# Each quad of half-precision x loaded as two transfers, one for each pair of images, issued one step apart

### Which function is being tuned?

```python
out = relu(conv2d_same(x, w1, b1))        # x: 16 x 16 x 512 x 512, float32
x = conv2d_same(out, w2, b2) + x
x_left = jnp.pad(x[..., :W - 1], ((0, 0), (0, 0), (0, 0), (1, 0)))
xc = x - x_left
In_max = jnp.abs(xc).max()                # over all images, rows and channels
x1 = part_quant1(xc, In_max, BIT, en=1)   # lsb is a power of two made from In_max
...                                       # fit of image 0's blocks on two base channels -> rr
return rr + x_left
```

### Which lines change?

The one transfer of a quad becomes two. The first, of the first pair's two images, is issued at the turn of GpSimd's loop where the whole was issued, the second, of the other pair's two images, one turn later. Both stand ahead of their turn's difference and both make the same two waits for the ring's slot. Readers of a quad (TensorE and VectorE) wait for both, as the count that they wait for is doubled by `LOADS`.

```diff
-LOADS = 1
+LOADS = 2
...
-        def load_quad(quad):
+        def load_quad(quad, q):
...
             row = X0 + TILE * quad.tile
-            of = p.x[row:row + TILE, :, 2 * quad.group:2 * quad.group + 2]
-            pool.dma_start(quad_x(quad), of.rearrange("r c q i w -> (r c) (q i) w")).then_inc(bx_in[quad.n % XG], 16)
+            of = p.x[row:row + TILE, :, 2 * quad.group + q]
+            pool.dma_start(quad_x(quad)[:, 2 * q:2 * q + 2, :], of.rearrange("r c i w -> (r c) i w")
+                           ).then_inc(bx_in[quad.n % XG], 16)
...
-            if t in plan.quad_at:
-                load_quad(plan.quad_at[t])
+            for q in range(LOADS):
+                if t - q in plan.quad_at:
+                    load_quad(plan.quad_at[t - q], q)
```

### Where does the old version spend its time?

One profiled execution on the slowest core, in us unless ns is written; L12 is line 12 of the kernel. 1 busy time (PEld: TensorE's weight loads), 2 busy tenths in 40 slices (PEclk: granted clock), 3 DMA queues, 4 the chain that ended last, 5 costly groups with the idle time before them and its releaser, 6 DMA issues.

```text
span 1813.4 us, 78537 instructions; the slowest of 8 cores (1794.7 to 1813.4 us)
## 1 busy us (share of the span) xinstructions
PE 1687.3 (93%) x35788; PEld 730.4 (40%) x35788; DVE 1563.7 (86%) x1001; ACT 1320.8 (73%) x1364; POOL 1360.5 (75%) x882
## 2 busy tenths in 40 slices
PE   7888999999999999999999999999999899989795
PEld 3443444443344434433444333333334344444343
DVE  5875899979897998879897997898888789989896
ACT  5553888887888888887888777777778856756563
POOL 1322889998889979988998877787788457677486
PEclk8998999999999999999999999999999999999998
DMA  6885877668666867587666998898986358777674
GB/s 201 232 210 103 135 109 105 92 103 146 102 94 102 147 102 107 87 131 128 105 95 103 189 190 165 156 191 172 184 147 93 130 162 305 254 261 250 208 258 153
DMA packets 184863, 281.34 MB, mean 155 GB/s; under 512 B 14640, under 2 KB 145872, under 8 KB 184528
## 3 DMA queue, kind: packets, MB, share of 16 engines
q0 software_dynamic: 122496, 121.65, 46.9%
q1 hardware_dynamic: 61760, 154.61, 26.2%
q10 hardware_dynamic: 272, 0.00, 0.0%
HBM read 349.47 MB, written 48.39 MB: 219 GB/s over the span
## 4 chain that ended last, share of the span: by engine, by line
PE 75%; DVE 9%; issue 7%; ACT 4%; POOL 2%; DMA 1%; SPq 1%; another core or an unknown queue 0%; DVEq 0%; POOLq 0%; ACTq 0%
PE P L1082 75%; DVE xl_a L1314 2%; DVE hl_a L1324 1%; DVE maxes_a L1343 1%; DVE most_e_a L1319 1%; POOL ot_a L920 1%; ACT y_a L1035 1%; POOL early_a L909 1%; DVE yt_a L1338 1%; ACT hh_a L1029 1%; DMA bsum_a<-in_brows 1%; ACT hh_a L1025 1%; DMA xy_a<-in_own 1%; DVE most_d_a L1357 0%; ACT P L992 0%
## 5 line engine op out<-in xcount | busy, mean ns | idle before, releaser
L1082 PE MATMUL P<-x_a,w_a 64*32 64x512 f16 (+1 forms) x14736 | 1225.9, 382 | 28.6 <-issue 20.3
L1082 PE MATMUL P<-hh_a,w_a 64*64 64x512 f16 (+1 forms) x10944 | 1135.9, 382 | 18.2 <-issue 13.3
L943 POOL TENSOR_TENSOR early_a<-y_a 128x1024 f16<-128x1024 f16 x456 | 860.5, 1897 | 191.6 <-ACT y_a L1035 149.8
L1082 PEld LDWEIGHTS P<-hh_a,w_a 64*64 64x64 f16 (+1 forms) x10944 | 412.0, 98 | 676.3 <-issue 240.2
L1035 ACT ACTIVATE y_a<-P,bias_a 128x1024 f16<-128x1024 f32 x456 | 509.9, 1118 | 239.2 <-PE P L1082 237.7
L1357 DVE TENSOR_REDUCE most_d_a<-early_a 128x1 f32<-128x2048 f16 x228 | 519.8, 2280 | 96.9 <-POOL early_a L943 96.3
L1349 DVE TENSOR_REDUCE most_x_a<-x_a 128x1 f32<-128x2048 f16 x232 | 527.7, 2275 | 0.0
L1082 PEld LDWEIGHTS P<-x_a,w_a 64*32 64x32 f16 (+1 forms) x14736 | 472.0, 97 | 96.0 <-issue 44.3
L1029 ACT ACTIVATE hh_a<-P,bias_a 128x1024 f16<-128x1024 f32 x400 | 442.6, 1106 | 14.0 <-PE P L1082 14.0
L909 POOL TENSOR_TENSOR early_a<-yt_a 128x1024 f32<-128x1024 f32 x64 | 121.8, 1904 | 230.5 <-DVE yt_a L1338 118.4
L1082 PE MATMUL P<-hh_a,wh_a 64*32 64x512 f16 (+1 forms) x1656 | 255.1, 384 | 24.7 <-ACT P L992 16.7
(11 more groups left out here) (108 smaller groups left out, 1165.8 us busy)
## 6 DMA issues: line engine op xcount, KB each, us to landing
x_a<-in_x POOLq DMA_DIRECT2D x232, 512.0 KB, 6.4
xt_a<-in_x SPq DMA_DIRECT2D x72, 512.0 KB, 6.9
xy_a<-in_own SPq DMA_DIRECT2D x64, 512.0 KB, 7.3
out<-ot_a SPq DMA_DIRECT2D x64, 512.0 KB, 5.7
rt_a<-rr_scratch SPq DMA_DIRECT2D x40, 512.0 KB, 7.7
y_scratch<-yt_a SPq DMA_DIRECT2D x16, 512.0 KB, 8.7
ot_a<-y_scratch SPq DMA_DIRECT2D x16, 512.0 KB, 8.8
rr_scratch<-xt_a SPq DMA_DIRECT2D x64, 64.0 KB, 5.9
```

Of the source, the lines that this page charges most:

```text
L943: nc.gpsimd.tensor_tensor(out=d16[:, u.m % DC, :, :], in0=y[:, :, 1:W + 1], in1=y[:, :, 0:W], op=ALU.subtract).then_inc(bd_done, 1)
L1082: mm = nc.tensor.matmul(P[to, :], kernel[rows, :], src[rows, :], start=first, stop=last, skip_group_check=True)
```

### What were the times without the change?

| | before |
|---|---|
| median of 3 runs | 1820.34 us |
| the profiled execution's own time | 1815.24 us |
| its span (slowest core; all cores 1794.7 to 1813.4) | 1813.4 us |
| TensorE busy | 1687.3 us (93%) |
| VectorE busy | 1563.7 us (86%) |
| GpSimd busy | 1360.5 us (75%) |
| ScalarE busy | 1320.8 us (73%) |
| chain that ended last: TensorE, VectorE, issue, ScalarE, GpSimd | 75%, 9%, 7%, 4%, 2% |
| software queue, the quads: packets, MB, share of 16 DMA engines | 122496, 121.65, 46.9% |
| quad transfer, issue to landing, median | 6.4 us |

### What was predicted before the run?

TensorE was taken to set the sweep's pace, GpSimd close behind. A mostly fixed second issue would use GpSimd's slack, costing 5 to 20 or 20 to 60 us; the likeliest sum was +16 us, 1836 us, range 1815 to 1866 us.

### Did it help?

Run time went up by 1.4%.

| | before | after |
|---|---|---|
| median of 5 runs | 1817.81 us | 1843.85 us |
| ratio, 95% interval | 1 | 1.0135 (1.0109 to 1.016) |
| profiled execution: its time, its span | 1815.24, 1813.4 us | 1840.64, 1838.8 us |
| GpSimd busy | 1360.5 us | 1525.0 us |
| VectorE busy | 1563.7 us | 1596.7 us |

The split made the kernel slower by 1.35%, about 25 us.

The account below looks back on a forecast made before the run.

Parts of the forecast that it names:

- The pace of the sweep: In the sweep, TensorE sets 5.23 us per quad; GpSimd needs 4.48 back to back, leaving about 0.7 us slack.
- held for mostly fixed: GpSimd's 0.787 us per quad issue was taken as mostly independent of the rows moved, so a second issue adds time.
- the prediction's 182.5 and 140: Issue time added on GpSimd over the sweep: 182.5 us if all is fixed, 140 us if about 0.6 us is.
- the stronger of two cases: Issue all fixed: a quad costs GpSimd 5.28 us, above 5.23; waits nearly used up, 20 to 60 us more.
- the milder case: About 0.6 us of an issue fixed: the fit's backlog drains slowly, ScalarE and TensorE wait 5 to 20 us.
- the sum of +16 us: The prediction's likeliest total for the whole kernel: 16 us slower, 1836 us.
- GpSimd's own part of the fit: GpSimd's work for the fit, about 45 us, which no longer fits in gaps if the issue is all fixed.
- the loads are not waited for: Quad loads land in 6.4 us, issued about 21 us ahead; landing one step later was to cost nothing.
- The way to the other side: Issue time goes by bytes moved: two halves cost 0.4 us each, GpSimd's load unchanged, kernel at 1819 us, no slower.

### Why was the prediction right in the outcome, and where its sizes were off?

The main cause: each issue of a converting transfer holds GpSimd for about 0.74 us whether it moves 512 or 256 KB, and GpSimd had only 0.75 us to spare per quad (the 512 KB of x that two steps of the sweep share). Two issues instead of one took that slack. It is shown by the kernel with the split transfers untouched and every second difference on GpSimd made shorter by 0.67 us (1.90 to 1.23 us): it took 1810.7 us, against 1843.9 with the split alone and 1817.8 before. The range that was forecast, 1815 to 1866 us, holds the time before the change too, so that the time fell in it is a weak test; what was tested is the direction, slower, and the mechanism.

- The pace of the sweep was taken as 5.23 us per quad, set by TensorE, with GpSimd 0.7 us behind it. That held: after the change GpSimd is at 5.19 us back to back, and TensorE waits for ScalarE (29.5 us, before 2.5), and ScalarE for GpSimd (56.1 us, before none), since the ring of five buffers between the two is full.
- The issue was held for mostly fixed, which no row of before could show. It was: 787 ns for 512 KB and 738 for 256 KB. On a line through the two, about 0.69 us is fixed and 0.05 us goes with each 256 KB. The added time was 159.9 us (342.4 less 182.5), between the prediction's 182.5 and 140.
- That all of the issue is fixed and a quad costs 5.28 us, above the pace, was the stronger of two cases, worth 20 to 60 us. It didn't come: 5.19 us is just below 5.23. The forecast for the milder case, 5 to 20 us, was then too small; the measured loss is 26 us (1843.85 less 1817.81), and the sum of +16 us was a value between the two cases rather than the outcome of either. The mis-sized term is what a backlog costs once the slack is nearly gone. In the milder case the 140 us were to fit into GpSimd's idle time nearly whole. In the sweep GpSimd was idle 185.9 us before (mean of eight cores), its work grew by 152.2 us, and 55.3 us of idle time stayed unused, so the sweep grew by 21.6 us. That some waits can't be used was said for the stronger case alone.
- GpSimd's own part of the fit was put at about 45 us. The profile of before has 59.6 us of it in the sweep (28 subtractions and the like of 1.95 to 2.38 us on `xt`). So GpSimd had less room for bursts than the sum took.
- With the transfers whole and GpSimd held by a small subtraction until a quad took 4.96 us, 0.27 us under the pace, the kernel already lost 23 us. Part of that can be the subtraction's effect on VectorE, which comes next.
- What the sum left out is VectorE. The prediction counted GpSimd's time alone; after the change VectorE is busy 30 us longer for the same work (1593.8 against 1563.6 us, mean of eight cores), since single instructions of it last longer beside a GpSimd without gaps: 16 float32 additions of two tiles in SBUF took 39.8 us instead of 30.0. With the transfers whole and a quad at the same 5.19 us on GpSimd, by a subtraction instead of the second issue, VectorE was busy 71 us longer and the kernel took 1872.9 us. How the 26 us of the change divide between the full ring and VectorE's longer instructions isn't shown; both go away together when GpSimd's differences are made shorter.
- That the loads are not waited for held nearly: TensorE waited for them 8.7 us at the weight loads and 4.8 us at matmuls in the sweep (mean of eight cores), and never before the change. With both halves issued in the same turn these waits were 0.5 and 0.2 us, and the kernel took 1846.4 us, no less.
- The way to the other side, an issue that costs half for half the bytes, is ruled out by the 738 ns.

The Trainium skill, page "DMA: Bandwidth & Descriptors", section "Anatomy of one DMA — SWDGE (gpsimd) path", which is on transfers issued from GpSimd, calls descriptor generation small and says that many descriptors can be emitted before the added cost shows. The trace agrees as to the second: twice the bytes add 0.05 us to 0.74. Whether it is small depends on the engine's slack; here 232 more of them were 1.35% of the kernel.

### What carries over to other kernels?

Before one transfer on GpSimd is made into two, look at what an issue costs there and at GpSimd's idle time in that stage, per round of the loop and not as a share of the span: 75% busy over the span was 228.62 of 250 us, 91%, in the middle of the sweep, and 248.00 after the split. An engine in a ring with others can lose time before its own beat reaches theirs: here the kernel lost 23 us with a quad at 4.96 us on GpSimd against a pace of 5.23. Bursts of other work, here the fit, need slack to be worked off; that this is the reason is argued, not shown by itself. Smaller transfers pay only where something waits for the landing, and here nothing did.

### What did the runs show of the hardware?

The issue's cost on GpSimd is nearly all fixed: 787 ns for 512 KB in 128 x 4 rows of 2 KB, 738 ns for half of it.

TensorE's granted clock fell behind gaps of a few microseconds. On core 4 after the split TensorE was busy without a gap at 1.00 (2.4 GHz) up to 750.9 us, stood until 754 us, then worked without a gap at 0.50 (1.2 GHz) until 760 us and at 1.00 again from 761 us. It was the same around a gap of about 4 us that ended near 572 us, with 0.50 from 573 to 575 us. Before the split it was 1.00 throughout that part of the sweep on this core.

VectorE and GpSimd are not independent when both work on SBUF. VectorE's addition of two float32 tiles in SBUF, 1.20 us at its fastest, had a median of 1.89 us before and of 4.01 us with GpSimd held by three subtractions per quad (5.33 us of them and the issue, back to back). Instructions of VectorE with one tile and a scalar got longer too: four of 128x1024 float32 took 2.7 us in all before and 5.3 after the split, four of 128x16 with a scalar from SBUF 1.2 and 4.8 (means of eight cores). The Trainium skill, page "SBUF — State Buffer", section "SBUF: two separate sides", says that a VectorE instruction with two SBUF inputs and a GpSimd instruction that reads SBUF take a shared pair of ports by an exclusive lock, for the whole instruction, whoever starts first. The longer additions, and the reductions that kept their 2.27 us, agree. The 9.63 us that one addition stood in the split are longer than one lock accounts for: four differences ended on GpSimd meanwhile, so it was not served when the first of them ended. That was not expected; on core 3 one took 12.23 us, after the change as with the extra subtraction of 336 columns, and on core 2 after the change 13.65 us. Which rule decides who comes next isn't shown.

By the same page of the Trainium skill, "SBUF — State Buffer", section "Who interferes with whom", a VectorE `tensor_tensor` takes only the pair's read side and descriptor generation needs the write side, which the Trainium skill marks as inferred. That would let VectorE in during an issue but not during a subtraction, and would make the issue the cheaper way to hold GpSimd, as the 30 us between the two kernels at 5.19 us have it. The long addition doesn't agree with it as it stands: issues began at 1122.64, 1125.23 and 1127.83 us while it waited, and it ended only at 1131.58 us, which for 1.20 us of work puts its start at about 1130.4 us (an estimate), as the difference of 1128.59 us ended and the fourth issue began. So why the kernel with the second issue was the cheaper one stays open.
